# Layer norm and graph product: transposed x from HBM for pairs 8 to 15, with their means sent through HBM

**Profiler page.** The page is one execution under the profiler, slowest core; times in us unless marked ns, Lnnn a source line. Parts: engine busy times, 40 slices in busy tenths (PEclk is TensorE's granted clock), DMA queues, the critical chain, the costliest instruction groups (busy, mean ns, idle before and its releaser), DMA issues.

```text
span 398.0 us, 4942 instructions
## 1 busy us (share of the span) xinstructions
PE 391.9 (98%) x1831; PEld 325.5 (82%) x1831; DVE 343.7 (86%) x390; ACT 210.5 (53%) x208; POOL 60.7 (15%) x149
## 2 busy tenths in 40 slices
PE   8999999999999999999999999999999999999996
PEld 7888888888888888888888888888888888888884
DVE  4999989888768799999998679999998589999943
ACT  4546453543635657548554655646655544754800
POOL 2539452543600000000000000000000100000000
PEclk9999999999999999999999999999999999999999
DMA  7957664864625996754789984554799974465134
GB/s 248 413 211 296 222 252 183 309 259 173 239 105 189 352 263 259 259 203 165 227 320 291 259 324 159 217 211 138 286 329 296 238 298 148 170 233 220 76 66 145
DMA packets 16567, 92.06 MB, mean 231 GB/s; under 512 B 1904, under 2 KB 1904, under 8 KB 7024
## 3 DMA queue, kind: packets, MB, share of 16 engines
q1 hardware_dynamic: 15120, 80.48, 54.4%
q0 software_dynamic: 1136, 10.49, 10.9%
q10 hardware_dynamic: 288, 0.79, 0.7%
HBM read 84.41 MB, written 9.44 MB: 236 GB/s over the span
## 4 chain that ended last, share of the span: by engine, by line
PE 91%; DVE 5%; issue 2%; ACT 1%; POOL 0%; DVEq 0%; POOLq 0%
PE acc L605 28%; PE acc L606 28%; PE acc L609 28%; PE acc L715 1%; PE acc L696 1%; PE acc L710 1%; PE acc L711 1%; PE acc L721 1%; DVE bn L459 1%; DVE aL L441 1%; DVE vf L496 1%; DVE xc L474 1%; DVE aL L453 1%; DVE hL L483 0%; DVE mv L468 0%
## 5 line engine op out<-in xcount | busy, mean ns | idle before, releaser
L605 PE MATMUL acc<-aH,V 128*128 128x512 f32 x436 | 172.0, 395 | 0.0
L606 PE MATMUL acc<-aH,V 128*128 128x512 f32 x436 | 170.7, 392 | 0.0
L441 DVE TENSOR_TENSOR aL<-raw,aH 128x2048 fp32r<-128x2048 f32 (+1 forms) x67 | 137.2, 2071 | 11.5 <-ACT aH L313 11.5
L313 ACT ACTIVATE aH<-raw 128x2048 fp32r<-128x2048 f32 (+1 forms) x67 | 116.5, 1742 | 32.2 <-PE acc L609 31.7
L609 PE MATMUL acc<-aL,V 128*128 128x512 f32 x436 | 125.7, 391 | 0.0
L609 PEld LDWEIGHTS acc<-aL,V 128*128 128x128 f32 x436 | 81.8, 188 | 18.2 <-DVE aL L441 0.3
L606 PEld LDWEIGHTS acc<-aH,V 128*128 128x128 f32 x436 | 81.9, 188 | 16.9
L605 PEld LDWEIGHTS acc<-aH,V 128*128 128x128 f32 x436 | 81.9, 188 | 16.9
L447 DVE TENSOR_TENSOR aL<-S,aH 128x2048 fp32r<-128x2048 f32 x27 | 61.7, 2287 | 9.1 <-ACT aH L321 9.1
L319 ACT ACTIVATE aH<-S 128x1024 fp32r<-128x1024 f32 x27 | 28.7, 1063 | 66.4 <-PE acc L609 47.7
L430 DVE TENSOR_TENSOR S<-raw 128x1024 f32<-128x1024 f32 x27 | 33.1, 1225 | 3.2 <-DVE aL L447 0.9
(11 more groups left out here) (68 smaller groups left out, 297.2 us busy)
## 6 DMA issues: line engine op xcount, KB each, us to landing
raw<-adj SPq DMA_DIRECT2D x64, 1024.0 KB, 5.1
out<-res POOLq DMA_DIRECT2D x5, 1024.0 KB, 8.2
X<-xn SPq DMA_DIRECT2D x16, 256.0 KB, 5.2
w2s<-w SPq DMA_DIRECT2D x16, 256.0 KB, 2.8
raw<-xg SPq DMA_DIRECT2D x3, 1024.0 KB, 4.7
res<-xt POOLq DMA_DIRECT2D x1, 1024.0 KB, 7.7
res<-S POOLq DMA_DIRECT2D x1, 1024.0 KB, 7.0
out<-res SPq DMA_DIRECT2D x4, 256.0 KB, 2.5
```

The lines of the kernel that those rows point to most:

```text
L313: nc.scalar.activation(high_of(g)[:, 0:blocks], raw_of(c)[:, 0:blocks], ACT.Copy).then_inc(aH_ready, 2)
L441: nc.vector.tensor_tensor(low_of(g)[:, 0:blocks], raw_of(c)[:, 0:blocks], high_of(g)[:, 0:blocks].bitcast(f32), ALU.subtract).then_inc(aL_ ...
L605: nc.tensor.matmul(acc[:, bank], weights[0], high_of(g)[:, b], start=first, stop=False)
L606: return nc.tensor.matmul(acc[:, bank], weights[1], high_of(g)[:, b], start=False, stop=False)
```

**Starting point.**

- time, median of 3: 401.11 us (400.54 to 401.27)
- the profiled execution: 400.38 us, span 398.0 us
- PE busy: 391.9 us, 98%
- DVE busy: 343.7 us, 86%
- ACT busy: 210.5 us, 53%
- POOL busy: 60.7 us, 15%
- bytes moved by DMA: 92.06 MB, mean 231 GB/s
- granted TensorE clock: 1.00

**Computes.**

```python
def _layernorm(x, axis=-1, eps=1e-05):
    m = jnp.mean(x, axis=axis, keepdims=True)
    v = jnp.var(x, axis=axis, keepdims=True)
    return (x - m) / jnp.sqrt(v + eps)

h = jnp.maximum(_layernorm(x), 0.0)                     # x: 4096 x 256
support = concatenate((adj @ h, adj, L0_gnn_x), axis=1) # adj: 4096 x 4096
out = x + support @ L0_gnn_weight + bias                # weight: 4608 x 256
```

**Change tried.** For pairs 8 to 15 x^T is loaded from HBM (a new input `xh`), the means are stored to HBM by one transfer and read back to all partitions by another, both issued by ScalarE, and VectorE subtracts them, straight into the layout that the transposes made. Their moments are taken five steps ahead instead of four. The rings of the statistics have four slots instead of two, that of w2 two instead of three, that of x three as before; the loads of x, w2 and x^T stand elsewhere in SyncE's order. GpSimd makes the inverse root of pair s+2, not s+1, ahead of the combination of pair s, and issues the copy of x^T into the first pass's output at s = 14, not 8.

```diff
+W2RING = 2
+TURNED = 8
+STATS = 4
...
+        means = nc.dram_tensor("means", (PAIRS, P, 2), f32).ap()
...
+        def centred_T(s):
+            return hT[s % 2] if s < TURNED else xc[:, s % 2]
...
 @block.sync
             def load_x(s):
+                if s >= XRING:
+                    if s < TURNED + XRING:
+                        sp.wait_ge(xc_ready, s - XRING + 1)
+                    else:
+                        sp.wait_ge(bn_ready, s - XRING + 1)
                 sp.dma_start(X[:, s % XRING], xn[s]).then_inc(x_loaded[s % XRING], 16)
+            def load_xT(s):
+                if s >= TURNED + 2:
+                    sp.wait_ge(xc_ready, s - 1)
+                sp.dma_start(xT[:, s % 2], xh[s]).then_inc(xT_loaded[s % 2], 16)
             def load_w2(s):
-                sp.dma_start(w2s[:, s % XRING], w2[s]).then_inc(w2_loaded[s % XRING], 16)
+                if s >= W2RING:
+                    sp.wait_ge(vf_ready, s - W2RING + 1)
+                sp.dma_start(w2s[:, s % W2RING], w2[s]).then_inc(w2_loaded[s % W2RING], 16)
...
-            load_w2(2)
-            for s in range(XRING, PAIRS):
-                sp.wait_ge(xc_ready, s - XRING + 1)
-                load_x(s)
-                sp.wait_ge(vf_ready, s - XRING + 1)
-                load_w2(s)
+            for s in range(3, PAIRS):
+                if s < TURNED:
+                    load_x(s)
+                load_w2(s - 1)
                 sp.wait_ge(aL_ready, 2 * (before(s) + 1))
                 load_chunk(s)
+                if TURNED <= s + 2 < PAIRS:
+                    load_x(s + 2)
+                if s >= TURNED:
+                    load_xT(s)
+            load_w2(PAIRS - 1)
...
 @block.gpsimd
             invert_root(0)
+            invert_root(1)
             for s in range(PAIRS):
-                if s + 1 < PAIRS:
-                    invert_root(s + 1)
+                if s + 2 < PAIRS:
+                    invert_root(s + 2)
                 if s in FAST:
                     combine(s)
-                if s == PAIRS // 2:
+                if s == PAIRS - 2:
                     pool.dma_start(out[0], xt[0]).then_inc(out_filled, 16)
...
 @block.scalar
             def h_high(s):
-                act.wait_ge(hT_ready, s + 1)
+                if s < TURNED:
+                    act.wait_ge(hT_ready, s + 1)
+                else:
+                    act.wait_ge(xc_ready, s + 1)
                 if s >= 2:
                     act.wait_ge(vP_ready, s - 1)
-                nc.scalar.activation(hH[:, s % 2], hT[s % 2], ACT.Relu).then_inc(hH_ready, 1)
+                nc.scalar.activation(hH[:, s % 2], centred_T(s), ACT.Relu).then_inc(hH_ready, 1)
+            def send_means(s):
+                act.wait_ge(mv_ready, s + 1)
+                act.dma_start(means[s], mv[:, s % STATS, 0]).then_inc(mean_stored[s % 2], 16)
+            def spread_means(s):
+                act.wait_ge(mean_stored[s % 2], 16 * ((s - TURNED) // 2 + 1))
+                if s >= TURNED + 2:
+                    act.wait_ge(xc_ready, s - 1)
+                act.dma_start(mbc[:, s % 2], means[s].rearrange("p k -> (p k)").partition_broadcast(P))\
+                    .then_inc(mbc_loaded[s % 2], 16)
...
             for t in range(PAIRS):
+                if t >= 1 and t + 2 < PAIRS:
+                    h_high(t + 2)
                 if 1 < t + 1 < PAIRS:
-                    if t + 2 < PAIRS:
-                        h_high(t + 2)
                     v_high(t + 1)
                 a_high(t + 2)
+                if TURNED <= t + 5 < PAIRS:
+                    send_means(t + 5)
+                if TURNED <= t + 4 < PAIRS:
+                    spread_means(t + 4)
...
-                if t + 4 < PAIRS:
+                if t + 4 < TURNED:
                     deviation(t + 4)
+                if TURNED <= t + 5 < PAIRS:
+                    deviation(t + 5)
...
 @block.vector
+            def centre_T(s):
+                b = s % 2
+                n = 16 * ((s - TURNED) // 2 + 1)
+                dve.wait_ge(xT_loaded[b], n)
+                dve.wait_ge(mbc_loaded[b], n)
+                if s < TURNED + 2:
+                    dve.wait_ge(hT_ready, s - 1)
+                row = mbc[:, b].rearrange("q (p k) -> q k p", k=2).unsqueeze(1).to_broadcast([P, FH, 2, P])
+                nc.vector.tensor_tensor(centred_T(s).rearrange("q f (k p) -> q f k p", k=2),
+                                        xT[:, b].rearrange("q f (k p) -> q f k p", k=2), row, ALU.subtract)\
+                    .then_inc(xc_ready, 1)
...
             for t in range(PAIRS):
-                if t + 4 < PAIRS:
+                if t + 4 < TURNED:
                     moments(t + 4)
+                if t > 1 and t + 2 < PAIRS:
+                    h_low(t + 2)
                 if 1 < t + 1 < PAIRS:
-                    if t > 1 and t + 2 < PAIRS:
-                        h_low(t + 2)
                     v_low(t + 1)
-                if t + 4 < PAIRS:
+                if t + 4 < TURNED:
                     centre(t + 4)
+                if TURNED <= t + 5 < PAIRS:
+                    moments(t + 5)
+                    aggregate(t + 5)
                 if t < PAIRS - 1:
                     a_low(t + 2)
                 if t == 0:
                     h_low(3)
+                if TURNED <= t + 3 < PAIRS:
+                    centre_T(t + 3)
...
                 if t + 2 < PAIRS:
                     v_full(t + 2)
-                if t + 4 < PAIRS:
+                if t + 4 < TURNED:
                     invert(t + 4)
+                if TURNED <= t + 5 < PAIRS:
+                    invert(t + 5)
...
 @block.tensor
             for t in range(PAIRS):
-                if t + 2 < PAIRS:
+                if t + 2 < TURNED:
                     transpose(t + 2)
```

More of the change, by code:

```diff
@@ L59, in before, with build @@
     return max((m for m in range(max(n - 4, 0), n) if place(m) == place(n)), default=None)
-def build(nc, xn, xt, adj, xg, w1, w2, w3, bias, out):
+def build(nc, xn, xh, xt, adj, xg, w1, w2, w3, bias, out):
     f32 = mybir.dt.float32
@@ L97, in build @@
         bias_s = sb("bias_s", [P, FH])
-        ident = sb("ident", [P, P])
         scalars = sb("scalars", [P, 2])
         eps, warm = scalars[:, 0:1], scalars[:, 1:2]
[L101 to L106, removed]
+        bn = sb("bn", [P, STATS, 2, 6])
+        mv = sb("mv", [P, STATS, 2, 2])
+        sd = sb("sd", [P, STATS, 2])
+        r0 = sb("r0", [P, STATS, 2])
+        nwt = sb("nwt", [P, STATS, 4, 2])
+        rstd = sb("rstd", [P, STATS, 2])
         w1raw, w3raw = raw[:, 2, 0, :].rearrange("p (k f) -> p k f", k=2), raw[:, 2, 1, :].rearrange("p (k f) -> p k f", k=2)
@@ L112, in vb @@
                 return making.enter_context(nc.sbuf_tensor(name, shape, dt))
+            ident = vb("ident", [P, P])
             X = vb("X", [P, XRING, 2, F])
-            w2s = vb("w2s", [P, XRING, 2, F])
+            w2s = vb("w2s", [P, W2RING, 2, F])
             w1H = vb("w1H", [P, FH, F], f32r)
@@ L121, in build @@
             vf = vb("vf", [P, 2, 2, F])
+            xT = vb("xT", [P, 2, FH, 2 * P])
+            mbc = vb("mbc", [P, 2, 2 * P])
             Tf = vb("Tf", [P, 3, P])
@@ L137, in build @@
         x_loaded = [sem(f"x_loaded{i}") for i in range(XRING)]
-        w2_loaded = [sem(f"w2_loaded{i}") for i in range(XRING)]
+        w2_loaded = [sem(f"w2_loaded{i}") for i in range(W2RING)]
         raw_loaded = [sem(f"raw_loaded{i}") for i in range(4)]
+        xT_loaded = [sem(f"xT_loaded{i}") for i in range(2)]
+        mean_stored = [sem(f"mean_stored{i}") for i in range(2)]
+        mbc_loaded = [sem(f"mbc_loaded{i}") for i in range(2)]
         xg_half_loaded, res_loaded = sem("xg_half_loaded"), sem("res_loaded")
@@ L237, in invert_root @@
             def invert_root(s):
-                b = s % 2
-                var, r = mv[:, b, :, 1], r0[:, b]
+                b = s % STATS
+                var, r = mv[:, b, 1], r0[:, b]
                 half, r15, sq, cube = (nwt[:, b, k, :] for k in range(4))
                 pool.wait_ge(r0_ready, s + 1)
-                if s >= 2:
-                    pool.wait_ge(vf_ready, s - 1)
+                if s >= STATS:
+                    pool.wait_ge(vf_ready, s - STATS + 1)
                 nc.gpsimd.tensor_tensor(sq, r, r, ALU.mult).then_inc(newton, 1)
@@ L354, in deviation @@
                 act.wait_ge(mv_ready, s + 1)
-                if s >= 2:
-                    act.wait_ge(r0_ready, s - 1)
-                nc.scalar.activation(sd[:, s % 2], mv[:, s % 2, :, 1], ACT.Sqrt, bias=eps[:]).then_inc(sd_ready, 1)
+                if s >= STATS:
+                    act.wait_ge(r0_ready, s - STATS + 1)
+                nc.scalar.activation(sd[:, s % STATS], mv[:, s % STATS, 1], ACT.Sqrt, bias=eps[:]).then_inc(sd_ready, 1)
             def first_sum(p):
@@ L458, in moments, with aggregate @@
                 for k in range(2):
-                    last = nc.vector.bn_stats(bn[:, s % 2, k, :], X[:, s % XRING, k])
```

(27 more changed lines are left out.)

**Forecast.** TensorE was taken to set the pace of pass 0 from pair 8 on, with VectorE next. From 401.1 us, 3.5 gained and 0.8 lost early gave 398.4 us, range 397.0 to 401.4.

**Effect.** The kernel now needs 0.86% more time.

The changed kernel takes 404.09 us (median of 10 runs, 401.54 to 406.42) beside 400.65 us (400.27 to 401.68). The ratio is 1.0086, with a 95% interval of 1.0069 to 1.0104: slower by 0.9%, where 398.4 us was forecast. Its profiled execution took 404.61 us, with a span of 402.8 us.

The account below looks back on a forecast made before the run.

Parts of the forecast that it names:

- The failed step: Pass 0, pairs 8 to 15: means through HBM and 2 MB more of x^T were to cause no stall.
- The early loss: Pairs 2, 3 and 5: later combination on GpSimd, T some 2 us later, 0.8 us lost on TensorE.
- The gain: Pass 0, pairs 8 to 15: four transposes a pair leave TensorE's chain, 8 x 0.44 = 3.5 us won.
- VectorE keeps up: Pass 0: VectorE's subtractions come out about even, leaving about 0.2 us in the dearest steps of 6.94 us.
- The other side: Three early steps: late combination holds VectorE 2 us each, none absorbed, giving 403.6 us; slower had chance 0.11.

Follow-up runs that it names:

- the last two experiments: On the kernel with GpSimd's old order: 8-byte stores kept but unread, 401.37 us; the same with stores of 128 x 512 bytes, 396.49 us.

**Why the prediction was wrong.**

**The main cause.** For pairs 8 to 15 the changed kernel stores the means to HBM in pieces of 8 bytes, 128 of them for each pair. In the microseconds behind such a store, loads on another queue stood still: in the changed kernel 89 packets of 2 KB took over 1 us and up to 3.0 us, where the median is 0.084 us and the kernel before had none over 0.66 us. x then landed 9.3 us after its issue instead of 5.2, VectorE waited for it 8.1 us between 60 and 110 us, and TensorE, full there before, was busy 45.5 of the 48 us from 60 to 108. With the stores alone left out (and a row of w2 broadcast in place of the means) the kernel took 397.53 us instead of 404.09. With 1.5 MB of the added loads left out instead it took 403.51. On the kernel with GpSimd's old order put back, stores that nobody read cost as much as stores that were read (401.37 and 400.43 us, 0.997 and 1.000 of the kernel before beside each). Stores of 128 x 512 bytes in their place cost almost nothing (396.49 us, 0.987 of the kernel before, where it is 0.988 with no stores). The Trainium skill, "DMA: Bandwidth & Descriptors", Specifications, gives 512 B as the smallest transfer at full rate and says that below it the DMA does a read-modify-write. The runs agree that 512 bytes are harmless and 8 are not. The harm showed in the other queue's packets, though: those of 8 bytes took 9 ns each (median).

**The failed step: "The means travel through HBM a step ahead of their use ... I expect no stall from either."** The prediction priced the stores, and the 2 MB of x^T, at nothing. It asked whether the means would arrive in time, and they did, and whether there was room for the bytes, and there was: with the stores left out and GpSimd's old order the DMA engines were 76 to 77% busy from 60 to 108 us and TensorE never idled. It didn't ask what such a transfer does to the others in flight. The runs put 4.7 us on the stores with GpSimd's old order (400.43 to 395.76) and 6.6 us with the new (404.09 to 397.53). The load of x had little to spare: in the kernel before one was issued at 77.91 us, loads of x took 5.2 us to land, and the next moments began at 84.40, which leaves 1.3 us. With the change, but no stores and the old order, x was issued 5.7 to 7.6 us ahead of its moments, which leaves 0.5 to 2.4 us.

**The early loss: mechanism right, term too small.** GpSimd now makes the inverse root of pair s+2 ahead of the combination of pair s. The prediction said that the combination would so fall under VectorE's low part of the adjacency, that T would come 2 us later, and that this would cost 0.8 us on TensorE. T came 4.1 us later: for pair 2 the root put the combination off by 2.6 us, and its third operation then took 2.51 us instead of 0.92. The slack absorbed 1.7 us of this, as VectorE's low part of T began 2.4 us later. On TensorE the loss is 1.9 us at the full clock (pair 3 to 5 in 17.09 us instead of 15.22, with no stores). It is 3.4 us in the profiled execution of the changed kernel, where TensorE's idling was followed by 3.4 us at the lower clock; in the kernel without stores such idling was not. The old order alone brought the kernel from 404.09 to 400.43 us, and from 397.53 to 395.76 us where the stores were left out.

**The gain: right.** Taking the transposes out was put at 8 x 0.44 = 3.5 us. With neither loss in the way, pairs 7 to 15 took 55.10 us instead of 59.04, so 3.9 us. That kernel took 395.76 us in all, 1.8 us less than the 397.6 of the forecast without its loss. Of these 0.4 us are the larger gain, 0.6 the kernel before, which took 400.52 beside it and not 401.1, and some 0.6 lie outside the span.

**VectorE keeps up: right.** The subtraction of 128x512 took 683 ns, as the nearest row had said, in place of two of 352 ns:

```profile
L545 DVE TENSOR_TENSOR xc<-xT,mbc 128x512 f32<-128x512 f32 x8 | 5.5, 683 | 0.0
```

With both losses out VectorE kept up with steps of 6.89 us, and TensorE stayed full. The slack was said to be about 0.2 us in the dearest steps; 0.7 us of idling less 0.44 is nearer 0.3.

**The other side.** The prediction's strongest way to a slower kernel came close to the measured time, with 403.6 us, but by the wrong way: three early steps of 2 us each. The early part was 1.9 us; the rest of the loss were the stores.

**What stays open.** The 512-byte pieces also lie over 64 KB of HBM for each pair, where the 8-byte ones share 1 KB. Whether it is the size of a piece or that neighbours are written together was not told apart, nor was any size between tried, nor another queue for the stores. How a store holds up the loads isn't shown either; the records show only that it does. Part of the difference between kernels lies outside the span: the profiled time exceeds the span by 2.4 us in the kernel before and by 1.8 to 1.9 us in all those with the change. No run shows why.

**What to carry to other kernels.**

A few bytes a partition stored to HBM are not free because they are few: price them by what else is in flight, and look at the longest packet of a size (3.0 us here, 0.66 us in the kernel before, with the same median of 0.084 us). A DMA share near 1 with few bytes moved, here 100% at 48 GB/s, was a stall and not a full pipe. And before work is moved ahead of other work on an idle engine, see when its input comes and what it then pushes under the busiest stretch of the neighbour it shares memory access with.

**What was not expected of the hardware.**

- After the first store of 128 x 8 bytes to HBM all 16 DMA engines held a 2 KB load packet, for 2.5 to 3.0 us; after six of the other seven some or all did, for 1.0 to 2.8 us. Stores of 128 x 512 bytes did not do this (longest 0.63 us).
- Times are uneven with the 8-byte stores: the ten runs of the changed kernel spread over 4.9 us, the four of each kernel with no store over 0.7 us at most, the kernel before over 1.4 us. That the stall is the reason is not shown; beside the last two experiments the kernel before spread over 3.4 us too.
- A GpSimd operation of 128x128 that takes 0.46 us where nothing is in its way, and took 0.92 us at this place in the kernel before, took 2.51 us when it began under a two-input VectorE operation of 2.61 us.
